# Second expert layer: outputs scattered to their tokens' places after each block, no row fetches at the end; its weight splits on ScalarE and VectorE

## The diff under test

In the second layer each row carries two more columns, its destination row and its first expert's number (`XR = D + 2`). VectorE works out each block's destinations from them (`destinations`), ScalarE copies a block's outputs to one of four `yb` slots (`output_rows`), and GpSimd scatters these with four indirect DMAs for each block into `yd`, which lies in token order; rows that belong to no token lie out of bounds. At the end, SyncE loads `yd` with one plain DMA for each batch, and `combine` waits for it. The second layer's weights are split by ScalarE (`high_weights`) and VectorE (`low_weights`). For both layers the weights have four slots in place of three; the first layer still splits on GpSimd and fetches, with three `yb` slots. The second layer's `lay_out` no longer makes `back`.

```diff
+    XR = D + 2
+    YSLOTS = 4
+    YROWS = 2 * NTOK
...
-        hx = sb("hx", [P, NT, D])
-        w_raw = sb("w_raw", [P, 3, 3 * HID])
...
+        hx = sb("hx", [P, NT, XR])
+        hrow, row_id, row_best = hx[:, :, 0:D], hx[:, :, D], hx[:, :, D + 1]
+        w_raw = sb("w_raw", [P, 4, 3 * HID])
...
+        x_blk = sb("x_blk", [P, 3, R // P, XR])
+        dest = sb("dest", [P, 32, R // P], i32)
+        yb = sb("yb", [P, YSLOTS, R // P, D])
...
+                def load_outputs(b):
+                    if b >= 2:
+                        sp.wait_ge(combined, NB + b - 1)
+                    first = b * 2 * L
+                    src = yd[first:first + 2 * L, :].rearrange("(p j) d -> p (j d)", p=P)
+                    sp.dma_start(yg[:, b, :, :, :].rearrange("p t q d -> p (t q d)"), src).then_inc(y_in[b % 2], 16)
...
+                for i in range(NBLK[k], NBLK[k] + YSLOTS):
+                    sp.wait_ge(y_sent[i % YSLOTS], Y_SENT * (i // YSLOTS))
+                for b in range(NB):
+                    load_outputs(b)
...
+            def number_rows(k):
+                link(nc.gpsimd.iota(row_id.rearrange("p (b t) -> p b t", t=TPB), pattern=[[2 * L, NB], [2, TPB]],
+                                    base=0 if k else 1 << 20, channel_multiplier=2 * TPB,
+                                    allow_small_or_imprecise_dtypes=True))
...
                 for i in range(NBLK[k]):
-                    pool.wait_ge(wt_in[i % 3], W_IN[k] * (turn(k, 3, i) + 1))
-                    if i >= 3:
-                        pool.wait_ge(s["mm2"], start_of(k, job_of(k, i - 3) + 1))
-                    split_weights(w_raw[:, i % 3, 0:n_], wb_hi[:, i % 3, 0:n_], wb_lo[:, i % 3, 0:n_], s["w"])
...
+                def send_outputs(i):
+                    pool.wait_ge(s["te"], job_of(k, i) + 1)
+                    for q in range(R // P):
+                        pool.indirect_dma_start(
+                            out=yd, out_offset=bass.IndirectOffsetOnAxis(ap=dest[:, i, q:q + 1], axis=0),
+                            in_=yb[:, i % YSLOTS, q, :], in_offset=None, bounds_check=YROWS - 1,
+                            oob_is_err=False).then_inc(y_sent[i % YSLOTS], 16)
+
+                for i in range(NBLK[k]):
+                    send_outputs(i)
...
             send(1)
             experts(1)
-            fetch(1)
...
+                def high_weights(i):
+                    act.wait_ge(wt_in[i % 4], W_IN[k] * (turn(k, 4, i) + 1))
+                    if i >= 4:
+                        act.wait_ge(s["mm2"], start_of(k, job_of(k, i - 4) + 1))
+                    nc.scalar.activation(wb_hi[:, i % 4, 0:W_BLK[k]], w_raw[:, i % 4, 0:W_BLK[k]], ACT.Copy)\
+                        .then_inc(s["wh"], 1)
...
+                def output_rows(j):
+                    act.wait_ge(s["tr"], j + 1)
+                    i = block_of(k, j)
+                    at_least(act, y_sent[i % YSLOTS], Y_SENT * (i // YSLOTS))
+                    nc.scalar.activation(yb[:, i % YSLOTS, :, :].rearrange("p q d -> p (q d)"), ps[3][:, 1, :],
+                                         ACT.Copy).then_inc(s["te"], 1)
...
+                def destinations(i):
+                    dve.wait_ge(blk_in[i % 3], 16 * (turn(k, 3, i) + 1))
+                    nc.vector.scalar_tensor_tensor(out=dest[:, i, :], in0=x_blk[:, i % 3, :, D + 1],
+                                                   scalar=cnt[:, 2, i:i + 1], in1=x_blk[:, i % 3, :, D],
+                                                   op0=ALU.not_equal, op1=ALU.add).then_inc(s["id"], 1)
+
+                def low_weights(i):
+                    dve.wait_ge(s["wh"], i + 1)
+                    nc.vector.tensor_tensor(wb_lo[:, i % 4, 0:W_BLK[k]], w_raw[:, i % 4, 0:W_BLK[k]],
+                                            wb_hi[:, i % 4, 0:W_BLK[k]], ALU.subtract).then_inc(s["w"], 1)
...
             def combine(k, b):
                 s = mo[k]
-                dve.wait_ge(got[b], 16 * 2 * TPB * (k + 1))
+                if k == 0:
+                    dve.wait_ge(got[b % 3], 16 * 2 * TPB * (b // 3 + 1))
+                else:
+                    dve.wait_ge(y_in[b % 2], 16 * (b // 2 + 1))
```

More of the change, by code:

```diff
@@ L59, in mamba_moe_attention_moe_kernel @@
         xT = sb("xT", [P, NB, PAD + L])
+        with ExitStack() as during_blocks:
+            wb_hi = during_blocks.enter_context(nc.sbuf_tensor("wb_hi", [P, 4, 3 * HID], f32r))
+            wb_lo = during_blocks.enter_context(nc.sbuf_tensor("wb_lo", [P, 4, 3 * HID], f32r))
         big3 = sb("big3", [P, NG, NTOK])
@@ L87, in mamba_moe_attention_moe_kernel @@
         table = sb("table", [P, 2, 32], i32)
-        rw = sb("rw", [P, 3])
-        zero = sb("zero", [P, 512])
+        rw = sb("rw", [P, 4])
+        zero = sb("zero", [P, 4 * XR])
         wr = sb("wr", [P, E0])
@@ L181, in mamba_moe_attention_moe_kernel @@
         mu, var, r1, r2, t0, t1, t2, t3, gain, shift = (sm[:, k, :] for k in range(10))
-        top1, top2, best1, best2 = (sm[:, k, :] for k in range(16, 20))
+        top1, top2, best2 = (sm[:, k, :] for k in (16, 17, 19))
+        best1 = row_best
         loaded = sem("loaded")
@@ L212, in mamba_moe_attention_moe_kernel @@
         po = sems("po", "z sz gated tr gc o add")
-        gt = [sems(f"gt{k}", "lt hot prefix slot cum table back e1 gate" + " tk rz root" * k) for k in range(2)]
-        mo = [sems(f"mo{k}", "sent xt xh xl w h hi lo mm2 ye tr te " + " g sil um" * k) for k in range(2)]
+        gt = [sems(f"gt{k}", "lt hot prefix slot cum table" + " back" * (1 - k) + " tk rz root" * k) for k in range(2)]
+        mo = [sems(f"mo{k}", "sent xt xh xl w h hi lo mm2 ye tr te " + " g sil um id wh" * k) for k in range(2)]
         combined = sem("combined")
+        gate_in, gate_exp = sem("gate_in"), sem("gate_exp")
         blk_in = [sem(f"blk_in{i}") for i in range(3)]
-        wt_in = [sem(f"wt_in{i}") for i in range(3)]
-        y_out = [sem(f"y_out{i}") for i in range(2)]
-        got = [sem(f"got{b}") for b in range(NB)]
+        wt_in = [sem(f"wt_in{i}") for i in range(4)]
+        y_out = [sem(f"y_out{i}") for i in range(3)]
+        y_sent = [sem(f"y_sent{i}") for i in range(YSLOTS)]
+        y_in = [sem(f"y_in{i}") for i in range(2)]
+        got = [sem(f"got{b}") for b in range(3)]
         at = sems("at", "q qe v ve s mx p pt pts o add")
@@ L225, in mamba_moe_attention_moe_kernel @@
         out_d = out.rearrange("b (k p) d -> p (b k) d", p=P)
-        xs = nc.dram_tensor("xs", (ROWS, D), f32).ap()
+        xs = nc.dram_tensor("xs", (ROWS, XR), f32).ap()
         ys = nc.dram_tensor("ys", (NBLK[0] * R, D), f32).ap()
+        yd = nc.dram_tensor("yd", (YROWS, D), f32).ap()
         W1, W2 = slice(0, HID), slice(HID, 2 * HID)
@@ L318, in mamba_moe_attention_moe_kernel @@
         STORE_LAG = 6
+        Y_SENT = 16 * (R // P)
         def jobs(k):
@@ L427, in clear @@
                 sp.dma_start(xs[k * rows:(k + 1) * rows, :].rearrange("(p r f) d -> p r (f d)", p=P, f=4),
-                             zero[:, :].unsqueeze(1).to_broadcast([P, rows // (4 * P), 4 * D])).then_inc(zeroed, 16)
+                             zero[:, :].unsqueeze(1).to_broadcast([P, rows // (4 * P), 4 * XR])).then_inc(zeroed, 16)
             for k in range(2):
@@ L455, in load_weights @@
                 def load_weights(i):
[L456 removed]
+                    at_least(sp, s["w"], i - 3)
                     if k == 0:
[L458 removed]
+                        at_least(sp, s["xl"], job_of(k, i - 4) + 1 if i >= 4 else 0)
                     e = sp.value_load(table[0:1, 0, i:i + 1], min_val=0, max_val=EXPERTS[k] - 1)
                     for c, name in enumerate(names):
[L461 removed]
+                        dst = w_raw[:, i % 4, c * HID:(c + 1) * HID]
                         src = A[name][bass.ds(e, 1)]
                         if c < down:
[L464 removed]
+                            sp.dma_start(dst, src.rearrange("o d h -> d (o h)")).then_inc(wt_in[i % 4], 16)
                         else:
                             sp.dma_start(by_halves(dst), src.rearrange("o (b p) d -> p (o b) d", p=P))\
[L467 removed]
+                                .then_inc(wt_in[i % 4], 16)
                     if k == 0:
[L469 to L470 removed]
+                        sp.dma_start(rw[:, i % 4:i % 4 + 1], A["L0_ffn_rms_w"][bass.ds(e, 1)].rearrange("o d -> d o"))\
+                            .then_inc(wt_in[i % 4], 16)
                 def by_tile(rows):
@@ L476, in load_rows @@
                     at_least(sp, s["xt"], i - 2)
+                    if k:
+                        at_least(sp, s["id"], i - 2)
                     r = sp.value_load(table[0:1, 1, i:i + 1], min_val=0, max_val=ROWS - R)
@@ L481, in store_rows @@
                     sp.wait_ge(s["te"], job_of(k, i) + 1)
-                    sp.dma_start(by_tile(ys[i * R:(i + 1) * R, :]), yb[:, i % 2, :, :]).then_inc(y_out[i % 2], 16)
+                    sp.dma_start(by_tile(ys[i * R:(i + 1) * R, :]), yb[:, i % 3, :, :])\
```

(118 more changed lines are left out.)

17 lines of the change are left out of this document (7 added, 10 removed).

## What the kernel has to compute

```python
    x = x + _L0_attn_ref(_layernorm(x), ...)     # Mamba
    x = x + _L0_ffn_ref(_layernorm(x), ...)      # 14 experts, top 2, and 2 shared
    x = x + _L1_attn_ref(_layernorm(x), ...)     # causal attention
    x = x + _L1_ffn_ref(_layernorm(x), ...)      # 8 experts, top 2, and 1 shared

def _L1_ffn_ref(x, ln_scale, ln_bias, gate_w, Wg, Wu, Wd, sWg, sWu, sWd):
    xn = (xf - mu) * jax.lax.rsqrt(var + LN_EPS) * ln_scale + ln_bias
    probs = jax.nn.softmax(xn @ gate_w.T, axis=-1)
    tk_probs, tk_idx = jax.lax.top_k(probs, TOP_K)
    ...
    out = _swiglu(xf, sWg, sWu, sWd)
    for e in range(NUM_EXPERTS):
        out = out + w[:, e:e + 1] * _swiglu(xf, Wg[e], Wu[e], Wd[e])
```

## The kernel as it stood

| What | Value |
| --- | --- |
| Time, median of 3 runs | 1202.19 us (1201.62 to 1205.1) |
| Profiled execution: time, span | 1201.52 us, 1199.8 us |
| 985 to 1105 us: busy PE, DVE, ACT, POOL | 114.16, 107.10, 75.68, 59.63 us of 120; granted clock 1.00 |
| 1105 to 1130 us: the same | 17.30, 17.68, 13.73, 13.14 us of 25 |
| 1130 to 1200 us: the same | 0.00, 16.43, 0.00, 47.80 us of 70 |
| `x_blk<-xs`, 256 KB: issue to landing | 2.8 us |
| Chain of waits: first and last fetch start | 1112.90 us; the last one's landing begins at 1192.09 us |

### One profiled run, no edit

The page is one execution under the profiler, slowest core; times in us unless marked ns, Lnnn a source line. Parts: engine busy times, 40 slices in busy tenths (PEclk is TensorE's granted clock), DMA queues, the critical chain, the costliest instruction groups (busy, mean ns, idle before and its releaser), DMA issues.

```text
span 1199.8 us, 16011 instructions
## 1 busy us (share of the span) xinstructions
PE 894.4 (75%) x4818; PEld 681.7 (57%) x4818; DVE 858.0 (72%) x1491; ACT 738.3 (62%) x1461; POOL 746.3 (62%) x551
## 2 busy tenths in 40 slices
PE   1999577787778787777669999948777499999400
PEld 0763366666666665566547777726556377777300
DVE  6325599999999999647477777555766688888522
ACT  2338688888888888533348888746565266666300
POOL 1130489899999999716774454477455745552675
PEclk9996599999999999879679999968777599999755
DMA  4000675676676677201125775222011245552222
GB/s 108 5 9 4 161 244 176 169 224 197 179 219 195 186 203 209 54 1 40 53 75 146 199 199 161 62 66 52 28 36 36 64 121 158 175 160 75 71 79 70
DMA packets 137975, 140.09 MB, mean 117 GB/s; under 512 B 15418, under 2 KB 97316, under 8 KB 137892
## 3 DMA queue, kind: packets, MB, share of 16 engines
q1 hardware_dynamic: 128884, 122.18, 35.5%
q0 software_dynamic: 8192, 16.79, 4.9%
q10 hardware_dynamic: 816, 0.11, 0.1%
HBM read 76.65 MB, written 62.39 MB: 116 GB/s over the span
## 4 chain that ended last, share of the span: by engine, by line
PE 46%; DVE 23%; ACT 13%; issue 8%; POOL 7%; DMA 1%; DVEq 0%; SPq 0%; POOLq 0%; ACTq 0%; PEldq 0%
DVE arena L1180 10%; PE ps L1522 8%; PE ps L1524 7%; PE ps L1523 7%; POOL big L630 5%; PE ps L1610 3%; PE ps L1580 2%; PE ps L1795 2%; ACT arena L765 2%; POOL arena L582 2%; ACT arena L775 2%; DVE h_lo L1376 2%; PE ps L1754 2%; PE ps L1569 2%; ACT arena L764 1%
## 5 line engine op out<-in xcount | busy, mean ns | idle before, releaser
L582 POOL TENSOR_TENSOR arena<-arena 128x1024 f32<-128x1024 f32 x128 | 299.2, 2367 | 32.2 <-DVE arena L1180 30.4
L1180 DVE TENSOR_TENSOR_SCAN arena<-arena,ps 128x1024 f32<-128x1024 f32 x128 | 285.0, 2270 | 22.4 <-PE ps L1610 14.4
L607 POOL DMA_INDIRECT xs<-hx,slot x128 | 127.2, 994 | 101.9 <-DVE slot L1258 65.7
L630 POOL DMA_INDIRECT big<-ys,back x128 | 123.4, 964 | 72.8 <-issue 38.4
L1580 PE MATMUL ps<-ident,arena 128*128 128x128 f32 x1088 | 146.6, 285 | 22.6 <-POOL arena L582 19.9
L775 ACT ACTIVATE arena<-arena,bT 128x256 f32<-128x256 f32 x344 | 145.4, 494 | 0.0
L1580 PEld LDWEIGHTS ps<-ident,arena 128*128 128x128 f32 x1088 | 128.4, 147 | 29.9 <-POOL arena L582 25.3
L1610 PE MATMUL ps<-ident,arena 128*128 128x128 f32 x688 | 99.6, 291 | 53.2 <-DVE arena L1180 39.4
L1610 PEld LDWEIGHTS ps<-ident,arena 128*128 128x128 f32 x688 | 79.9, 149 | 94.8 <-ACT arena L775 81.9
L764 ACT ACTIVATE arena<-softplus_dt,Aneg 128x512 f32<-128x512 f32 x128 | 91.7, 716 | 37.8 <-DVE arena L1180 37.8
L597 POOL CAST wb_hi<-w_raw 128x512 fp32r<-128x512 f32 (+1 forms) x52 | 38.9, 748 | 120.1 <-PE ps L1524 120.1
(11 more groups left out here) (274 smaller groups left out, 2079.4 us busy)
## 6 DMA issues: line engine op xcount, KB each, us to landing
xs<-zero SPq DMA_DIRECT2D x16, 2304.0 KB, 10.9
arena<-bc_rows SPq DMA_DIRECT2D x64, 512.0 KB, 5.4
x_blk<-xs SPq DMA_DIRECT2D x52, 256.0 KB, 2.8
ys<-tail SPq DMA_DIRECT2D x52, 256.0 KB, 2.4
w_raw<-in_L_ffn_w SPq DMA_DIRECT2D x58, 128.0 KB, 2.2
w_raw<-in_L_ffn_Wg SPq DMA_DIRECT2D x23, 128.0 KB, 2.4
w_raw<-in_L_ffn_Wu SPq DMA_DIRECT2D x23, 128.0 KB, 2.4
w_raw<-in_L_ffn_Wd SPq DMA_DIRECT2D x23, 128.0 KB, 2.6
```

The lines of the kernel that those rows point to most:

```text
L582: nc.gpsimd.tensor_tensor(hc[M % 3], h[N % 3], row.unsqueeze(1).to_broadcast([P, NG, L]), ALU.mult)\
L607: pool.indirect_dma_start(out=xs, out_offset=bass.IndirectOffsetOnAxis(ap=slot[:, q, t:t + 1], axis=0), in_=hx[:, t, :], in_offset=None).t ...
L630: pool.indirect_dma_start(out=yg[:, b, t, q, :], out_offset=None, in_=ys[0:NBLK[k] * R, :], in_offset=bass.IndirectOffsetOnAxis(ap=back[:, ...
L1180: nc.vector.tensor_tensor_scan(h[N % 3].rearrange("p g t -> p (g t)"), dA[N % 2].rearrange("p g t -> p (g t)"), ps[N % 2][:, :, :].rearran ...
```

## Expected

The blocks and, behind them, GpSimd's 64 fetches bound the kernel's end. Combine from 1128 us plus 22, 4 and 2.5 gave 1157 us of span; 5 us for blocks and `lay_out` gave 1154 us, range 1140 to 1170.

## Measured

The kernel now needs 4.2% less time.

The changed kernel takes 1150.72 us (median of 8 runs, 1147.99 to 1153.49) against 1201.36 us (median of 8) for the kernel before: a ratio of 0.9578, 95% interval 0.9561 to 0.9595, or 50.6 us less. The profiled execution has a span of 1151.0 us.

What follows compares the result with a forecast made beforehand.

Steps and rivals of the forecast that it cites:

- the fetches at the end: Behind the last block: 64 GpSimd fetches, 1112.90 to 1192.09 us, 1.24 us each, bound the end; the change removes them.
- The tail: Kernel end: combine from some 1128 us, 22.1 us operations, some 4 loads, 2.5 last store; span 1157 us, 43 below 1200.
- The blocks: Second layer's blocks, about 5.5 us each: without GpSimd's split, TensorE's 5.5 us of `h_lo` waits mostly go; 5 us with `lay_out`.
- shorter `lay_out`: Second layer's `lay_out`: shorter by some 2 us, counted within the 5 us taken for it and the blocks together.
- chain of steps: Blocks: `h_lo` 1212 ns, 686 beside fetching only; VectorE gains a split of about 1.0 us; ScalarE 3.5 to 5.0 us, under TensorE.
- The way to the other side: GpSimd in the blocks: four scatters at 1.9 us make 7.6 us per block, 48 us longer, 1203 us; slower given 0.03.

## Looking back

### Why the prediction was right: the fetches at the end were paced by GpSimd, one instruction after another

The main cause of the 50.6 us is that 64 row fetches, issued one by one by GpSimd behind the last block, are gone. From the first one's start to the last one's they were 79 us on the chain that set the end (1112.9 to 1192.1 us, 63 steps of 1.26 us; the forecast divided by 64), with VectorE's combine waiting 50.4 us for them. That they set the end was shown by leaving out half of them: with 32 of 64 the kernel before took 1162.5 in place of 1201.9 us, 1.23 us for each. That it was GpSimd's instructions, and not the landing of the rows, is read from the traces: GpSimd started one each 1.26 us and waited for no landing in between, and each landed within 2.4 to 3.5 us, with 64 as with 32.

**The tail (right in its mechanism and its sum, with terms that nearly cancelled; 44.2 us measured).** The forecast put the first operation of the combine near 1128 us and 22 us of operations, 4 of waits for loads and 2.5 for the last store behind it: 28.5 us. The trace has it start at 1123.4 us, and from there to the end 27.6 us. Three terms were off and nearly cancelled, which is luck. The 64 operations of 347 ns keep VectorE busy for 18.1 us, not 22.1, as each starts some 0.27 us after the one before and so overlaps it; the trace before showed this already, with 18.4 us for the same 64. The idle time between them is 5.4 us, 5.1 of it for loads. From the last operation to the end it is 4 us in place of 2.5: SyncE issues the eight stores of `x` behind all eight loads, between 1141.0 and 1146.9 us, and they take 4.3 us to land, where a store in the kernel before took 2.4. Whether this is the reason is not shown: with half of the fetches left out the end came 5.0 us after the last operation, and there each store followed its batch. The loads began at 1114.4 us (forecast near 1117), under the last shared jobs, and a load of 512 KB took 3.7 us to land at the median (estimated at 4).

**The blocks (right, and under-sized; that the start of the combine came out is in part luck).** The forecast gave 5 us to faster blocks and a shorter `lay_out`. The stretch from ScalarE's table load ahead of the layer to the first operation of the last combine is 8.1 us shorter: 3.8 us ahead of the first block's first work on TensorE (23.6 to 19.8 us), 4.5 from there to the last block's (121.0 to 116.5 us), and 0.2 lost behind it. As the changed kernel came to this stretch 3.5 us later, the combine starts 4.6 us sooner, near the 5 us forecast. (Without these 5 us the forecast's sum was 1157 us of span; less 5 it is 1152, and the forecast time of 1154 us stands 2 us above that, where the kernel before took 1.7 us more than its span.) The forecast's chain of steps holds: `h_lo` fell from 1212 to 685 ns, what it also takes beside a GpSimd that issues only DMAs; the weights' low part costs VectorE 959 ns (about 1.0 us forecast) and the high part ScalarE 858 ns (0.9 forecast); ScalarE's busy time for a block rose from 3.5 to 4.3 us, not to 5.0, as its operations overlap too (from 990 to 1085 us 77.34 of 95 us, 5.30 us for a block); TensorE, which had waited for `h_lo`, is now busy without a gap in the records, at 5.30 us for a block in place of 5.52. Of itself this part is small: with the splits moved and the fetches kept, the kernel took 1196.9 us, 5.1 us less than before (ratio 0.9955, interval 0.9939 to 0.9972). There a block took 5.37 us: with three weight slots the split on ScalarE waited for a free one, 5.7 us in 115, and ScalarE's copy of a block's outputs out of PSUM (`ya`), for which TensorE waits, stood behind it. With four slots it waited for none; the fourth slot alone was not tried. The 2 us that the forecast gave to the shorter `lay_out` can't be told apart: with the splits moved and `lay_out` as it was, 3.2 of the 3.8 us ahead of the first block were there already.

**The way to the other side (a GpSimd above TensorE's pace does cost the gain, and the change escapes it by the move of the splits).** The forecast named a GpSimd that needs 7.6 us for each block, by scatters of 1.9 us, as the way in which the kernel could end slower. The scatters did not take that long: they start 1.29 us apart in the changed kernel, 5.2 us for the four of a block, and GpSimd keeps pace with TensorE's 5.30 us by a hair: in the 115 us from 990 us on, its waits behind the first scatter sum to about 26 us, of which 20 us are the 0.3 us between two DMA instructions. With the splits back on GpSimd beside the scatters it needed 8.1 us for each block, TensorE went on in each block 0.10 us after a split had ended, and the kernel took 1211.6 us, 0.7% slower than the kernel before (ratio 1.0066, interval 1.0042 to 1.0089) and 61 us above the changed one. So the two parts are not a large gain and a small one that add up: with the splits left on GpSimd, the scattered outputs did not pay.

**What the forecast did not have.** The changed kernel reaches the second expert layer 3.5 us later in the profiled execution. The delay is there at the third table load of ScalarE, ahead of the first expert layer: 508.3 us in it and 508.1 us in the kernel with the splits put back, which has the same buffers, but 504.9, 505.6 and 506.1 us in the kernel before and in the two made from it. The instructions up to there are those of before but for longer rows in the clearing of `xs` and the placement of tiles; which of these does it wasn't tried, and stays open. By these traces, one execution each, it takes back 2 to 3 us of the gain.

**Why `h_lo` was slow beside the split.** In all traces `h_lo`, with both inputs in SBUF, is slow where GpSimd runs tensor operations (1212 ns in the kernel before, 912 ns with the splits put back beside scatters) and takes 684 to 686 ns where GpSimd issues only DMAs or nothing; `hv`, with one input in PSUM, takes 683 to 688 ns in each. The order of time in the kernel before (start, length in us) shows how:

```profile
1047.04 0.82 POOL L597 CAST wb_hi<-w_raw 128x768 fp32r<-128x768 f32 x1 [2.46 <-PE ps L1524]
1047.38 1.03 DVE L1376 TENSOR_TENSOR h_lo<-hv,h_hi 128x512 fp32r<-128x512 f32 x1
1047.95 2.16 POOL L598 TENSOR_TENSOR wb_lo<-w_raw,wb_hi 128x768 fp32r<-128x768 f32 x1
...
1049.15 1.51 DVE L1376 TENSOR_TENSOR h_lo<-hv,h_hi 128x512 fp32r<-128x512 f32 x1
```

The cast ends at 1047.86 us and the first `h_lo` at 1048.41; the subtraction ends at 1050.11 and the second `h_lo` at 1050.66. So it is in all 43 cases in this layer in which an `h_lo` started while GpSimd split weights: it ended 0.54 to 0.55 us after GpSimd's operation did, however far that one had come. The Trainium skill, in "SBUF — State Buffer", section "SBUF: two separate sides", says that VectorE and GpSimd share a port pair under an exclusive lock, for which an operation with two SBUF inputs on VectorE contends with a GpSimd operation that reads SBUF, and that the one which comes second is held up for the whole of the other. The traces agree with it, by the 0.54 to 0.55 us and by the pair of 1212 and 685 ns for the one operation and 683 and 688 ns for the other. The Trainium skill, in "GPSIMD Engine Reference", section "Engine selection", puts elementwise operations with two inputs at about twice VectorE's time on GpSimd. The traces agree: the subtraction of 768 columns took GpSimd 1.82 to 1.84 us where no `h_lo` ran at its start (with the splits put back), and 2157 ns at the mean in the kernel before, where an `h_lo` or `x_lo` ran at each start, against 959 ns on VectorE.

### What to carry to other kernels

Row fetches or scatters by indirect DMA cost GpSimd, which issued them here, 1.26 to 1.29 us for 128 rows from start to start: count them, and move them from a stretch where nothing else runs to one where that engine has time. First work out that engine's sum for one round of the loop and compare it with the pace of the bottleneck; here four scatters (5.2 us) just fit under TensorE's 5.30 us, while four scatters and a split (8.1 us) turned a gain of 50.6 us into a loss of 9.7. When a wait is taken out, look at what the queue behind it does: the eight stores that had followed their batches came in one bunch behind the loads, and each took 4.3 us to land in place of 2.4. Sum a run of short operations by the distance of their starts, not by their durations.

### What was not expected of the hardware

- VectorE's short operations overlap: 64 of 347 ns each took 18.1 us of busy time, about 0.27 us from start to start within a run of four.
- An `h_lo` that started during a cast or subtraction on GpSimd ended 0.54 to 0.55 us after it, in 43 of 43 cases: it was held for the rest of GpSimd's operation, not slowed in proportion.
- The scatters on GpSimd leave `h_lo` alone: 685 ns beside 88.4 us of scatters in 115 us, as against 1212 ns beside tensor operations on GpSimd that were busy for less of the time (56.7 us).
- A scatter here, with a bound for rows that are left out, keeps GpSimd busy for hardly longer than a fetch: 982 ns at the median against 945 (means 1028 and 952), both with 0.3 us to the next.
